# Layer and RMS norms of finished blocks computed inside the attention loops

**Profiler page.** The page is one execution under the profiler, slowest core; times in us unless marked ns, Lnnn a source line. Parts: engine busy times, 40 slices in busy tenths (PEclk is TensorE's granted clock), DMA queues, the critical chain, the costliest instruction groups (busy, mean ns, idle before and its releaser), DMA issues. The chain is left out here.

```text
span 1387.5 us, 23744 instructions
## 1 busy us (share of the span) xinstructions
PE 993.3 (72%) x8398; PEld 707.4 (51%) x8398; DVE 819.4 (59%) x1660; ACT 570.6 (41%) x1633; POOL 532.0 (38%) x507
## 2 busy tenths in 40 slices
PE   4996597169999955655995499216965999984491
PEld 2564354057777743543664355104534777763250
DVE  4676534755555595694775555355775666655632
ACT  3454134144455533033552256113543666671160
POOL 3342123533333374022331144453425666651344
PEclk9898599579999956875996589657996999995595
DMA  9100112300000010000001122110000000000122
GB/s 329 41 2 13 38 27 62 117 0 1 2 1 2 1 18 0 13 28 1 1 3 31 69 56 70 48 32 1 2 1 1 2 2 2 2 2 0 47 61 75
DMA packets 36433, 41.83 MB, mean 30 GB/s; under 512 B 3448, under 2 KB 30464, under 8 KB 35504
## 3 DMA queue, kind: packets, MB, share of 16 engines
q1 hardware_dynamic: 31312, 28.84, 6.7%
q0 software_dynamic: 4864, 9.97, 2.9%
q10 hardware_dynamic: 144, 1.50, 0.3%
HBM read 30.34 MB, written 9.96 MB: 29 GB/s over the span
## 5 line engine op out<-in xcount | busy, mean ns | idle before, releaser
L1428 POOL DMA_INDIRECT oT_s<-token_rows,token_of x88 | 86.0, 977 | 208.4 <-POOLq L1198 111.5
L746 DVE TENSOR_REDUCE kv<-bank 128x8 f32<-128x1024 f32 x96 | 116.9, 1223 | 66.5 <-PE bank L646 66.5
L817 ACT ACTIVATE work<-bank 128x1024 f32<-128x1024 f32 x96 | 98.2, 1023 | 133.4 <-PE bank L655 133.4
L302 PE MATMUL bank<-small,xn 128*128 128x128 f32 x144 | 33.9, 411 | 140.5 <-DVE xn L260 71.7
L646 PE MATMUL bank<-kv,qT 32*128 32x512 f32 x384 | 112.9, 713 | 15.5 <-POOL kv L618 15.5
L2036 POOL TENSOR_TENSOR work<-work,tiny 128x512 f32<-128x512 f32 x64 | 66.4, 1040 | 124.6 <-DVE tiny L1942 124.5
L626 POOL TENSOR_TENSOR kv<-kv,small 128x512 f32<-128x512 f32 x48 | 50.0, 1042 | 152.5 <-DVE kv L754 152.5
L287 POOL TENSOR_TENSOR stat<-stat 128x4 f32<-128x4 f32 x52 | 52.2, 1024 | 143.6 <-DVE stat L253 137.7
L302 PEld LDWEIGHTS bank<-small,xn 128*128 128x128 f32 x144 | 27.0, 217 | 145.5 <-DVE xn L1683 52.4
L2499 ACT ACTIVATE work<-bank,tiny 128x128 f32<-128x128 f32 x256 | 91.7, 424 | 15.3 <-DVE tiny L2437 15.3
L655 PE MATMUL bank<-kv 32*128 32x256 f32 x512 | 77.4, 420 | 0.5 <-ACT work L817 0.5
(11 more groups left out here) (370 smaller groups left out, 2736.1 us busy)
## 6 DMA issues: line engine op xcount, KB each, us to landing
sorted_y<-kv SPq DMA_DIRECT2D x22, 256.0 KB, 2.3
token_rows<-work SPq DMA_DIRECT2D x2, 1024.0 KB, 5.1
arena_a<-in_l_w_dram SPq DMA_DIRECT2D x2, 1024.0 KB, 7.0
work<-in_l_rows_dram SPq DMA_DIRECT2D x1, 2048.0 KB, 9.0
small<-in_small_dram ACTq DMA_DIRECT2D x1, 1468.0 KB, 6.4
oT_s<-token_rows,token_of POOLq DMA_INDIRECT x88, 2.6
two_T<-in_ctxT_dram SPq DMA_DIRECT2D x1, 1024.0 KB, 11.3
arena_a<-in_l_gate_dram SPq DMA_DIRECT2D x1, 1024.0 KB, 9.1
```

Of the source, the lines that this page charges most:

```text
L302: ins = pe.transpose(ps[bank][:, t * P:(t + 1) * P], src[:, c * TPC + t, :], ident[:])
L746: v.tensor_reduce(at, banks[:, 2 * h:2 * h + 2, :].rearrange("p g (j k) -> p g j k", j=4), AX_X, ALU.max, negate=True).then_inc(s_mx, 1)
L817: s.activation(prob[b % 2][:, h * 1024:(h + 1) * 1024], banks[:, 4:6, :].rearrange("p g k -> p (g k)"), ACT.Exp, scale=scale)\
L1428: g.indirect_dma_start(tile_in[:, j % GROUP, :], None, token_rows[layer], bass.IndirectOffsetOnAxis(ap=token_of[:, j:j + 1], axis=0))\
```

**Old kernel.**

| what | value |
|---|---|
| median of three runs | 1391.96 us (1389.37 to 1393.98) |
| the profiled execution, own time | 1389.33 us |
| its span in the trace | 1387.5 us |
| mean granted clock of TensorE | 0.824 of full speed |
| TensorE matmul busy | 993.3 us (72%) |
| DVE busy | 819.4 us (59%) |
| ScalarE busy | 570.6 us (41%) |
| GpSimd busy | 532.0 us (38%) |

**Task.**

```python
def _layernorm(x, axis=-1, eps=1e-05):   # (x - mean) / sqrt(var + eps)
    ...
x = x + tanh(g_xattn[0]) * L0_xattn(ctx, ctx, _layernorm(x))       # 16 heads of 8
x = x + tanh(g_ffn[0])   * L0_ffn(_layernorm(x))                   # routed experts
...                                                                # layer 1
x = x + tanh(g_xattn[2]) * L2_xattn(_layernorm(x), ctx)            # 16 heads of 8
x = x + tanh(g_ffn[2])   * L2_ffn(_layernorm(x))                   # routed experts
x = x + tanh(g_xattn[3]) * L3_xattn(_layernorm(x), ctx, ctx)       # 16 heads of 8
x = x + tanh(g_ffn[3])   * L3_ffn(_layernorm(x))

def L3_ffn(x):
    h = x + attention(rmsnorm(x, g1))       # 16 query heads, 4 key heads of 64
    return h + moe(rmsnorm(h, g2))          # x * rsqrt(mean(x*x) + 1e-6) * g
```

**Change tried.** In `attention16` DVE computes each block's mean and variance (bn_stats, bn_aggr) once its residual is added; GpSimd, five blocks behind the masking, computes rstd and writes the normed block to xn. In layer 3's use GpSimd also computes the RMS factor from the same variance, and ScalarE writes the RMS-normed rows to a free part of `kv`. In `attention_l3` ScalarE squares each finished block with a running sum, GpSimd takes the root, and ScalarE scales the rows into `ctxT`. The norms in `ffn_inputs` and `l3_inputs` go away, and the scaling of `l3q` by 0.125 moves to an earlier stage, `l2_inputs`.

```diff
 # attention16, GpSimd
+                    def norm_rows(b):
+                        mean, var, one = moments[:, b, 0:1], moments[:, b, 1:2], slice(b, b + 1)
+                        n = 1 if rms is None else 2
+                        gp.wait_ge(s_mv, b + 1)
+                        gp.tensor_scalar(rstd[:, b, 0:1], var, EPS, None, ALU.add).then_inc(s_rr, 1)
+                        if rms is not None:
+                            gp.tensor_scalar(rstd[:, b, 1:2], var, 1.0 + RMS_EPS, EPS * RMS_EPS, ALU.mult, ALU.add)\
+                                .then_inc(s_rr, 1)
+                        gp.wait_ge(s_rr, n * (b + 1))
+                        gp.tensor_tensor(rstd[:, b, 0:n], rstd[:, b, 0:n], stat[:, 5, 0:n], ALU.pow).then_inc(s_rs, 1)
+                        gp.wait_ge(s_rs, b + 1)
+                        if rms is not None:
+                            gp.tensor_scalar(less_mean[:, one], mean, rstd[:, b, 1:2], -1.0, ALU.mult, ALU.mult)\
+                                .then_inc(s_lm, 1)
+                        gp.tensor_scalar(xn[:, b, :], x[:, b, :], mean, rstd[:, b, 0:1], ALU.subtract, ALU.mult)
+
+                    lag = 5
                     mask_keys(0)
                     mask_keys(1)
                     for b in range(NB):
                         mask_queries(b)
                         if b + 2 < NB:
                             mask_keys(b + 2)
+                        if b >= lag:
+                            norm_rows(b - lag)
+                    for b in range(NB - lag, NB):
+                        norm_rows(b)
 # attention16, DVE
+                    def statistics(b):
+                        v.wait_ge(s_res, b + 1)
+                        if b >= 2:
+                            v.wait_ge(s_mv, b - 1)
+                        v.bn_stats(block_stats[:, b % 2, :], x[:, b, :]).then_inc(s_bs, 1)
+
+                    def moments_of(b):
+                        v.wait_ge(s_bs, b + 1)
+                        v.bn_aggr(moments[:, b, :], block_stats[:, b % 2, :]).then_inc(s_mv, 1)
+
                     def step(i, has):
 ...
                             join_queries(i)
+                        if has(i - 4):
+                            statistics(i - 4)
                         if has(i + 1) and i >= 0:
                             maxima(i + 1, 0)
+                        if has(i - 4):
+                            moments_of(i - 4)
                         if has(i - 2):
                             normalise(i - 2)
 # attention16, ScalarE
+                    def rms_norm(b):
+                        s.wait_ge(s_lm, b + 1)
+                        s.activation(rms[:, b, :], x[:, b, :], ACT.Identity, scale=rstd[:, b, 1:2],
+                                     bias=less_mean[:, b:b + 1])
 ...
                         if has(i + 1) and i >= 0:
                             place_values(i + 1)
+                        if has(i - 6) and rms is not None:
+                            rms_norm(i - 6)
 # ffn_inputs, DVE (and likewise its GpSimd, ScalarE and TensorE waits)
-                    if layer == 3:
-                        norm.vector(v, ch, xn[:], work2, 1e-6, centre=False, ready=s_xn)
-                    else:
-                        norm.vector(v, ch, x[:], xn[:], 1e-5, ready=s_xn)
 # l3_inputs
-                @block.vector
-                def _(v):
-                    ch = Chain(v, s_chain)
-                    norm.vector(v, ch, x[:], xn[:], 1e-5)
-                    rms.vector(v, ch, xn[:], work2, 1e-6, centre=False, ready=s_xn)
 ...
-                    g.wait_ge(s_w["att3"], 16 * 4)
-                    g.tensor_scalar(l3q, l3q, 0.125, None, ALU.mult)
 # attention_l3, ScalarE, at the end of each step
+                        if has(i - 2):
+                            squares(i - 2)
+                        if has(i - 3):
+                            rms_norm(i - 3)
+                    def squares(b):
+                        s.wait_ge(s_res, b + 1)
+                        s.activation(rms[:, b, :], xn[:, b, :], ACT.Square, accum_out=moments[:, b, 0:1])\
+                            .then_inc(s_sq, 1)
+
+                    def rms_norm(b):
+                        s.wait_ge(s_rs, b + 1)
+                        s.activation(rms[:, b, :], xn[:, b, :], ACT.Copy, scale=rstd[:, b, 0:1])
 # attention_l3, GpSimd, at the end of each step
+                        if has(i - 3):
+                            root(i - 3)
+                    def root(b):
+                        gp.wait_ge(s_sq, b + 1)
+                        gp.tensor_scalar(rstd[:, b, 1:2], moments[:, b, 0:1], 1.0 / P, RMS_EPS, ALU.mult, ALU.add)\
+                            .then_inc(s_ms, 1)
+                        gp.wait_ge(s_ms, b + 1)
+                        gp.tensor_tensor(rstd[:, b, 0:1], rstd[:, b, 1:2], stat[:, 5, 0:1], ALU.pow).then_inc(s_rs, 1)
```

More of the change, by code:

```diff
@@ L171, in build @@
         oT_s = sb("oT_s", [P, 1024])
-        stage = sb("stage", [P, 2, 256])
+        block_stats = sb("block_stats", [P, 2, 6])
+        moments = sb("moments", [P, NB, 2])
+        rstd = sb("rstd", [P, NB, 2])
+        less_mean = sb("less_mean", [P, NB])
         tiny = sb("tiny", [P, 64])
@@ L530, in _ @@
                     g.tensor_tensor(x[:], x[:], over(b_row["l2o"], NB), ALU.add)
+                    g.wait_ge(s_w["att3"], 16 * 4)
+                    g.tensor_scalar(l3q, l3q, 0.125, None, ALU.mult)
                 @block.scalar
@@ L562, in _, with attention16 @@
                     turned(0, 4, qT, "l2q_g", "l2q_b")
-        def attention16(keys, values, out_w, gate, scale):
+        rms_rows = {"attention": kv[:, 4096:6144].rearrange("p (b d) -> p b d", b=NB),
+                    "experts": ctxT.rearrange("p (b d) -> p b d", b=NB)}
+        EPS, RMS_EPS = 1e-5, 1e-6
+        def attention16(keys, values, out_w, gate, scale, rms=None):
             s_zero, s_wide, s_km, s_s, s_mx, s_t, s_qa, s_qm, s_sc, s_exp, s_vp = (
@@ L581, in attention16 @@
                 sem("normed_turned"), sem("normed_copied"), sem("projected"), sem("residual"))
+            s_bs, s_mv, s_rs, s_rr, s_lm = (sem("block_statistics"), sem("block_moments"), sem("block_rstd"),
+                                            sem("rms_terms"), sem("rms_factors"))
             km = [kv[:, i * 512:(i + 1) * 512] for i in range(2)]
@@ L845, in step @@
                             place_values(i + 1)
+                        if has(i - 6) and rms is not None:
+                            rms_norm(i - 6)
                     steps(step)
+                    if rms is not None:
+                        for b in range(NB - 2, NB):
+                            rms_norm(b)
         def strided(ap, dims):
@@ L1181, in ffn_inputs @@
         def ffn_inputs(layer):
-            norm = Norm(f"ffn{layer}")
-            s_xn, s_xt, s_xe, s_log, s_chain, s_th, s_g = (
-                sem("normed"), sem("turned"), sem("turned_copied"), sem("logits"), sem("vector_step"),
+            s_xt, s_xe, s_log, s_chain, s_th, s_g = (
+                sem("turned"), sem("turned_copied"), sem("logits"), sem("vector_step"),
                 sem("exponential"), sem("gates_ready"))
@@ L1193, in ffn_inputs @@
             both3 = both.rearrange("p (b k) -> p b k", k=kk)
-            src = work2 if layer == 3 else xn[:]
+            src = rms_rows["experts"] if layer == 3 else xn[:]
             logits, first, second, tmp, tmp2 = slot(2), slot(3), slot(4), slot(5), slot(6)
@@ L1205, in _ @@
                                      a["sh_down"].rearrange("(a p) d -> p a d", p=P)).then_inc(s_w["misc"], 16)
-                    rows = xn[:] if layer == 2 else work2
-                    if layer == 2:
-                        sp.wait_ge(s_xn, NC)
-                    else:
+                    rows = {0: work2, 2: xn[:], 3: src}[layer]
+                    if layer != 2:
                         sp.wait_ge(s_rows, 1)
@@ L1289, in _ @@
                         v.drain().then_inc(s_m, 1)
-                        v.tensor_tensor(work2, work2, over(b_row["g2"], NB), ALU.mult).then_inc(s_rows, 1)
+                        v.tensor_tensor(src, src, over(b_row["g2"], NB), ALU.mult).then_inc(s_rows, 1)
                     place(v, ch, CHOICES[layer], both3, s_cnt, s_seen, s_found)
-                @block.gpsimd
-                def _(g):
-                    norm.gpsimd(g)
                 @block.tensor
@@ L1300, in _ @@
                         if c < NC:
-                            pe.wait_ge(s_xn, c + 1)
                             transposes(pe, src, c, c).then_inc(s_xt, 1)
@@ L1334, in _ @@
                 def _(s):
-                    norm.scalar(s, xn[:])
                     for c in range(NC):
@@ L1612, in _ @@
                         kept_x = kT[:].rearrange("p (b d) -> p b d", b=NB)
-                        ch.link(v.tensor_tensor(kept_x, work2, bc(stat[:, 2, :], P), ALU.mult))
+                        ch.link(v.tensor_tensor(kept_x, rms_rows["experts"], bc(stat[:, 2, :], P), ALU.mult))
```

(21 more changed lines are left out.)

**Predicted.** It took TensorE's idle at four seams, where only normalisations run, as the time to save: 11, 12, 1 and 2, sum 26 us, less 5 us allowed for the loops, net 21 us: 1371 us, range 1360 to 1382.

**After the run.** Change in run time: -0.89%.

The changed kernel took 1379.43 us (median of four runs, 1376.93 to 1381.04) against 1391.53 us for the kernel before in the same comparison. The ratio is 0.9911, with a 95% interval of 0.9886 to 0.9935: faster by 12.1 us. The profiled execution took 1378.04 us, its span was 1376.2 us, and the mean granted clock 0.832.

What follows compares the result with a forecast made beforehand.

Steps and rivals of the forecast that it cites:

- The layer 0 and layer 2 seams: Behind the layer 0 and layer 2 attentions: 3.1 us in place of 8.7, saving 5.6 us each, 11 together.
- The terms written down: Last block's chain: bn_stats 0.3, bn_aggr 0.2, two GpSimd steps and power 1.0, scaled row 0.6, hand-offs and boundary 0.8: 3.1 us.
- The layer 3 seam: Behind layer 3's 16-head attention: idle from 16.8 to about 4.5 us, 12 saved, and 1 more from the moved query scaling.
- the allowance: For work moved into the loops: 0.1 us for each of 48 blocks, 5 us in all.
- The way to a slower kernel that the prediction named: GpSimd rows take 4 us, overrun 2.94 us idle by 1 us in 48 blocks, cost 48 us: 1414 us; slower 0.03.
- The grouped attention's loop: Layer 3, 16 query and 4 key heads: ScalarE gets about 0.65 us a block against 3.75 us of waiting for TensorE.
- the last seam and its logits: Seam ahead of the layer 3 experts: a gain of about 2 us.

**Why the prediction was right in direction and too large in size.**

**Forecast 1371 us, measured 1379.43: inside the range of 1360 to 1382, but 12.1 us were saved for the 21 forecast.** The main cause of the measured gain is the one named: at four seams between stages, normalisations of all rows, with TensorE idle, were replaced by the last blocks' rows. TensorE's wait between the last residual and the next transposes fell from 8.7 to 3.5 us behind the layer 0 and layer 2 attentions, from 15.6 to 7.4 us behind layer 3's 16-head attention, and from 4.5 to 2.1 us ahead of the layer 3 experts. With the first three kept, and the layer 3 grouped attention and the seam behind it put back as before, the kernel took 1376.27 us against 1391.91. The forecast landed in its range with one cost left out, one gain put too high and one allowance too large, and the last of these made up for part of the others.

**The layer 0 and layer 2 seams: right.** The last block's chain over DVE and GpSimd was put at 3.1 us and 3.5 were measured; 5.6 us of gain each were forecast, 5.2 came. The terms written down add up to 2.9, unless the rest is meant for the two small GpSimd steps. They erred against each other: the power was put at 1.0 us after a row with four columns and took 0.57 us with one, the scaled row was put at 0.6 us and took 0.81, and GpSimd began 0.85 us after the moments were there, as it was still at the block before, which the sum did not name.

**The layer 3 seam: right mechanism, mis-sized.** 13 us were forecast with the moved query scaling; 9.6 came (8.2 at the seam, 1.4 behind it). TensorE's idle was to be about 4.5 us and was 9.09. The forecast counted the last block's chain as if GpSimd were free. But with the RMS factors its rows take 2.54 us a block, six blocks of them stand behind the last masking, 15.3 us in all, and the last block's moments come 8.9 us after it, so GpSimd reached the last block 4 us late. With the distance of these rows behind the masking cut from five blocks to four this seam went from 7.43 to 5.55 us and the other two stayed. By the same rows a smaller distance still would not shorten it further (this was not run): at four blocks GpSimd waited 0.73 us for the moments of the third block from the end, and from there its rows are 2.6 us apart, while the residuals are 2.3 and 0.8 us apart.

**The 16-head loops: they fit, and the allowance was not needed.** 5 us were allowed, 0.1 us for each of 48 blocks. The distance between maskings stayed 4.98 us in layers 0 and 2 and 4.85 us in layer 3: the new rows, 1.8 us a block and 2.6 in layer 3, fitted GpSimd's idle of 2.94 and 2.81 us. The three stretches grew by 2.3 us, but 1.7 of it lies ahead of the first new row (0.8 in layer 0 ahead of its first masking, 0.9 in layer 3 at a lower clock), and 0.5 us stands at the end of layer 3's loop, where the new statistics come between the last two residuals. The way to a slower kernel that the prediction named, GpSimd rows of 4 us that overrun its idle by 1 us a block, did not happen.

**The grouped attention's loop: the step that failed.** For the attention of 16 query and 4 key heads in layer 3 the prediction set 0.65 us of ScalarE work a block against 3.75 us of ScalarE waiting for TensorE and charged nothing. The work came to 0.59 us, but the loop went from 11.39 to 11.92 us a block, 6.8 us in the stage. The idle time could hold only work queued ahead of the wait, and the new operations were queued behind it, right before the next exponentials; everything behind them, up to the output copy that TensorE's queries need, came later. TensorE, fully busy before at 11.39 us a block, then idled 0.49 us at those queries. With the same operations moved ahead of the two copies at which ScalarE waits, the period went back to 11.39 us, the stage from 204.6 to 198.5 us and the kernel to 1370.34 us. Of that kernel's profiled gain 6.0 us are this stage; 4.0 us more came from a higher clock at the logits behind it, which the order is not shown to have caused. The Trainium skill, "PSUM — Partial Sum Buffer", section "Engine vs sequencer instructions", says that the queues of ScalarE, VectorE and GpSimd are strict FIFO. The trace agrees: ScalarE waited 3.69 us for TensorE at the copies, with the square of an older block ready to run behind them.

Put together, 3.4 us were forecast too much at the layer 3 seam and 0.6 us at the first two, and 6.8 us were not charged in the grouped attention. Against them stand 2.7 us too much allowed for the stretches of the 16-head loops and 0.7 us more than the forecast 2 at the last seam and its logits. That leaves 21 - 10.8 + 3.4 = 13.6 us. The unchanged stages took 2.3 us more in the profile, which makes the 11.3 us between the two spans; the medians are 12.1 us apart.

**What to carry to other kernels.**

Before charging nothing for work put into a loop, find where in that engine's order its idle time stands, and ask whether the new operation is queued before or after the wait; with TensorE fully busy in a period, 0.59 us of ScalarE work in the wrong place showed as 0.53 us here. Work deferred by several blocks can be paid at the end of the loop: the rows that the lag leaves over stand behind the last step, and they cost when together they take longer than the pipeline takes to run empty. A stage boundary with a norm over all rows is worth breaking up, but count the last block's chain from when the engine is free, not from when the data are.

**What the runs showed of the hardware that was not expected.**

TensorE's clock at the transposes and logits ahead of the layer 3 experts differed between two kernels with the same code there. The changed kernel had the full clock (1.00, 2.4 GHz) in the 2 us of idle ahead of them and then about half (0.51, 1.2 GHz):

```profile
1242.50:1244.60 2.10, 0.02 (x1) 1.00 0.00 0
1244.60:1254.70 10.10, 10.10 (x48) 0.51 0.01 3
```

With ScalarE's square and scaling moved ahead of its copies in the grouped attention the clock stayed at 1.00, and the same 48 matmuls took 6.1 us:

```profile
1235.00:1237.00 2.00, 0.00 (x0) 1.00 0.00 0
1237.00:1243.10 6.10, 5.74 (x48) 1.00 0.02 5
```

(The columns are the stretch, its length, PE busy with its count, the granted clock and DMA.) The idle and the stretch before it were alike in both: 2 us, behind 6.06 us of matmuls in 8.2 us and 5.72 us in 8.4 us. In the kernel with GpSimd's rows four blocks behind the masking the clock fell between: the first eight transposes took 1.07 us, as at full clock, and from about 1 us after their start the rest ran at 0.50. What decided it was not found. The four executions of the kernel with the square and scaling moved took 1366.35, 1367.92, 1372.76 and 1373.46 us, and only the first was profiled, so it is not known whether the others ran these 48 matmuls at the lower clock. Their mean granted clocks, 0.833, 0.832, 0.830 and 0.828 in that order, would fit it for the slower two. The power on GpSimd grew with its columns: 0.57 us for one, 0.73 for two, 1.02 for four.
